# Two accumulating scatters per block without a wait for each other, and 256 spare rows, in a fused attention and mixture-of-experts kernel

## What was changed

A scatter of a block used to wait until the scatter issued just before it had landed. Now both scatters of block b wait only for the scatter of the other half of block b-1, and not for each other. The slots without a token of half 0 go to one set of 128 spare rows and those of half 1 to another, so two scatters in flight together never add to the same row; the host's index table, the tables' arithmetic, the rows' initial stores and the waits for these follow from that.

```diff
-    accd = nc.dram_tensor("accd", [T + 128, C], F32, kind="Internal").ap()
-    zsd = nc.dram_tensor("zsd", [SLOTS + 128, ZROW], I32, kind="Internal").ap()
+    accd = nc.dram_tensor("accd", [T + 256, C], F32, kind="Internal").ap()
+    zsd = nc.dram_tensor("zsd", [SLOTS + 256, ZROW], I32, kind="Internal").ap()
...
-            e.dma_start(out=zsd[SLOTS:SLOTS + 128, :], in_=zrow_slot(5)).then_inc(s_zi, 16)
-            e.dma_start(out=accd[T:T + 128, :], in_=zrow[:, 0:C].bitcast(F32)).then_inc(s_zi, 16)
+            for h in range(2):
+                r = SLOTS + h * 128
+                e.dma_start(out=zsd[r:r + 128, :], in_=zrow_slot(4 + h)).then_inc(s_zi, 16)
+                e.dma_start(out=accd[T + h * 128:T + h * 128 + 128, :],
+                            in_=zrow[:, 0:C].bitcast(F32)).then_inc(s_zi, 16)
...
         def scatter_o(e, b, h):
             e.wait_ge(s_ev, 2 * b + h + 1)
-            if h == 1 or b > 0:
-                e.wait_ge(s_sca[1 - h], 16 * (b + h))
+            if b > 0:
+                e.wait_ge(s_sca[1 - h], 16 * b)
             e.indirect_dma_start(
                 out=accd[:, :],
...
-            e.tensor_scalar(v1, v1, rtab_s[:, 113:114], None, ALU.subtract)
-            e.drain()
-            e.tensor_tensor(v1, v1, v2, ALU.mult)
-            e.drain()
-            e.tensor_scalar(zidx[:, :], tb[:, 520:520 + 2 * NB], rtab_s[:, 113:114], None, ALU.add)
+            e.tensor_tensor(v1, v1, bc_mid(rtab_s, 111, 113, NB), ALU.subtract)
+            e.drain()
+            e.scalar_tensor_tensor(v1, v1, float(-SLOTS), v2, ALU.add, ALU.mult)
+            e.drain()
+            e.scalar_tensor_tensor(zidx[:, :].rearrange("p (b h) -> p b h", h=2), v1, float(SLOTS),
+                                   bc_mid(rtab_s, 111, 113, NB), ALU.add, ALU.add)
...
-            e.memset(zrow_slot(5)[:, 513:515].bitcast(F32), -1.0)
-            e.tensor_copy(zrow_slot(5)[:, 512:513], idtab_s[:, 16:17])
+            for h in range(2):
+                e.memset(zrow_slot(4 + h)[:, 513:515].bitcast(F32), -1.0)
+                e.tensor_copy(zrow_slot(4 + h)[:, 512:513], idtab_s[:, 16 + h:17 + h])
```

More of the change, by code:

```diff
@@ L95, in build_core_program @@
     rtab_in = nc.dram_tensor("rtab", [128, RT_COLS], F32, kind="ExternalInput").ap()
-    idtab_in = nc.dram_tensor("idtab", [128, 17], I32, kind="ExternalInput").ap()
+    idtab_in = nc.dram_tensor("idtab", [128, 18], I32, kind="ExternalInput").ap()
     y_out = nc.dram_tensor("y", [T, C], F32, kind="ExternalOutput").ap()
     x1d = nc.dram_tensor("x1d", [T, C], F32, kind="Internal").ap()
-    accd = nc.dram_tensor("accd", [T + 128, C], F32, kind="Internal").ap()
-    zsd = nc.dram_tensor("zsd", [SLOTS + 128, ZROW], I32, kind="Internal").ap()
+    accd = nc.dram_tensor("accd", [T + 256, C], F32, kind="Internal").ap()
+    zsd = nc.dram_tensor("zsd", [SLOTS + 256, ZROW], I32, kind="Internal").ap()
     w1d = nc.dram_tensor("w1d", [NTAB, 4096], BF16, kind="Internal").ap()
@@ L168, in build_core_program @@
         rtab_s = es.enter_context(nc.sbuf_tensor("rtab_s", [128, RT_COLS], F32))
-        idtab_s = es.enter_context(nc.sbuf_tensor("idtab_s", [128, 17], I32))
+        idtab_s = es.enter_context(nc.sbuf_tensor("idtab_s", [128, 18], I32))
         rW_s = es.enter_context(nc.sbuf_tensor("rW_s", [128, CCH * E], F32))
@@ L412, in pool_program @@
                         in_=zrow_slot(t), in_offset=None).then_inc(s_zs[t % 6], 16)
-            e.wait_ge(s_zi, 32)
+            e.wait_ge(s_zi, 64)
             for i in range(6):
@@ L1152, in _host_consts @@
     rtab[:, 118] = p
-    idtab = (np.arange(17, dtype=np.int32)[None, :] * 128 + np.arange(128, dtype=np.int32)[:, None])
+    idtab = (np.arange(18, dtype=np.int32)[None, :] * 128 + np.arange(128, dtype=np.int32)[:, None])
     return {
```

## The computation

```python
x = x + _layernorm(attention(_layernorm(x), Wq, Wk, Wv, Wo))      # 16 heads, causal, ALiBi bias
x = x + _layernorm(ffn(_layernorm(x), ...))

def ffn(x, ...):                                  # E = 8 experts, TOP_K = 2, HF = 2048
    z = _layernorm(x, ln_g, ln_b)
    probs = softmax(z @ rW + rb)
    topv, topi = top_k(probs, 2)
    w = mask / sum(mask)                          # mask: the two chosen probabilities, else 0
    hid = gelu(einsum('bth,ehf->btef', z, W1) + b1)
    outs = einsum('btef,efh->bteh', hid, W2) + b2
    return x + sum(outs * w[..., None], axis=2)
```

## Baseline

| quantity | value |
|---|---|
| median of 3 runs | 2225.49 us (2224.68 to 2257.68) |
| profiled execution, its own time | 2227.97 us |
| its span on the slowest core (core 1) | 2226.1 us |
| spans of the 8 cores | 2211.3 to 2226.1 us |
| TensorE matmul busy | 1686.8 us, 76% |
| GpSimd busy | 396.0 us, 18% |
| DMA of the whole span | 376.11 MB, mean 169 GB/s |
| `accd<-ob,tokI` in the chain that ended last | 32% of the span |
| granted TensorE clock, 1500 to 1534 us | 1.00 |

### Its profile

How to read it: one execution, slowest core, us unless ns; L and a number is a source line. 1 busy time by engine, 2 the same in 40 slices (tenths; PEclk the granted TensorE clock), 3 DMA queues, 4 the chain that set the end, 5 groups by cost and what they waited for, 6 DMA issues and landing times.

```text
span 2226.1 us, 28443 instructions; the slowest of 8 cores (2211.3 to 2226.1 us)
## 1 busy us (share of the span) xinstructions
PE 1686.8 (76%) x8177; PEld 752.6 (34%) x8177; DVE 885.0 (40%) x2104; ACT 745.6 (33%) x1587; POOL 396.0 (18%) x401
## 2 busy tenths in 40 slices
PE   1399588889889889889654444999888999898920
PEld 0244233322111111111121213665555565555610
DVE  4533763253654655646455564211111111111108
ACT  0000026666656556556311211221212222212204
POOL 1000000000000000000001114433433433444210
PEclk9999775555555555555576556999999999999965
DMA  9619859999999970000453425999999999999977
GB/s 176 125 20 114 94 64 111 111 109 109 109 109 109 110 87 1 1 0 1 133 170 123 135 113 198 313 291 299 298 294 297 298 299 298 296 300 293 293 185 272
DMA packets 115938, 376.11 MB, mean 169 GB/s; under 512 B 8648, under 2 KB 50104, under 8 KB 92240
## 3 DMA queue, kind: packets, MB, share of 16 engines
q0 software_dynamic: 97504, 305.19, 66.0%
q1 hardware_dynamic: 18288, 69.10, 9.5%
HBM read 391.18 MB, written 125.70 MB: 232 GB/s over the span
## 4 chain that ended last, share of the span: by engine, by line
PE 42%; DMA 35%; DVE 9%; issue 5%; DVEq 4%; ACT 2%; ACTq 1%; SPq 0%; POOLq 0%; POOL 0%
DMA accd<-ob,tokI 32%; PE ps L543 14%; PE ps L528 13%; PE ps L479 5%; PE ps L602 4%; PE ps L495 3%; DMA xpp<-x 2%; DVE recf_s L913 2%; ACT slabs L700 2%; PE ps L510 1%; DVE x1t L972 1%; DVEq L997 1%; ACTq L731 1%; DVEq L766 1%; DVEq L769 1%
## 5 line engine op out<-in xcount | busy, mean ns | idle before, releaser
L700 ACT ACTIVATE slabs<-ps,alibi_s 128x512 bf16<-128x512 f32 (+2 forms) x896 | 451.9, 552 | 488.3 <-PE ps L528 487.1
L543 PE MATMUL ps<-slabs,vgD 128*65 128x512 bf16 (+2 forms) x836 | 334.9, 495 | 54.1 <-DVE slabs L945 54.0
L637 PE MATMUL ps<-zT,ring 128*128 128x256 bf16 x2944 | 342.0, 278 | 38.3 <-issue 19.7
L528 PE MATMUL ps<-qT,kT 64*128 64x512 bf16 (+2 forms) x896 | 330.5, 456 | 47.7 <-ACT slabs L700 40.5
L752 ACT ACTIVATE hid<-ps,b1g 128x256 bf16<-128x256 f32 x368 | 173.5, 474 | 559.9 <-PE ps L637 510.1
L656 PE MATMUL ps<-ring,hid 128*128 128x512 bf16 x1472 | 329.9, 386 | 7.5 <-DVE ob L1082 3.9
L637 PEld LDWEIGHTS ps<-zT,ring 128*128 128x128 bf16 x2944 | 272.3, 99 | 109.1 <-issue 45.3
L1082 DVE TENSOR_SCALAR ob<-ps,wsum 128x1024 f32<-128x1024 f32 x46 | 59.1, 1284 | 493.8 <-DMA accd<-ob,tokI 470.3
L945 DVE TENSOR_TENSOR slabs<-slabs,masks_s 128x512 bf16<-128x512 bf16 (+2 forms) x256 | 95.5, 383 | 323.1 <-ACT slabs L700 318.3
L913 DVE RECIPROCAL recf_s<-ps 1x512 f32<-1x512 f32 (+2 forms) x96 | 219.1, 2282 | 8.2 <-PE ps L543 5.8
L656 PEld LDWEIGHTS ps<-ring,hid 128*128 128x128 bf16 x1472 | 144.8, 99 | 184.5 <-issue 21.1
(11 more groups left out here) (153 smaller groups left out, 1084.3 us busy)
## 6 DMA issues: line engine op xcount, KB each, us to landing
w1d<-W POOLq DMA_DIRECT2D x32, 1024.0 KB, 38.6
w2d<-W POOLq DMA_DIRECT2D x32, 1024.0 KB, 38.7
xpp<-x SPq DMA_DIRECT2D x8, 1024.0 KB, 13.1
x0t<-x SPq DMA_DIRECT2D x16, 512.0 KB, 5.6
x1d<-x1t SPq DMA_DIRECT2D x16, 512.0 KB
accd<-accst SPq DMA_DIRECT2D x16, 512.0 KB, 3.1
x1T<-x1d SPq DMA_DIRECT2D x4, 2048.0 KB, 36.2
accT<-accd SPq DMA_DIRECT2D x8, 1024.0 KB, 15.7
```

Of the source, the lines that this page charges most:

```text
L528: e.matmul(PB[hp][:, 0:qw], lw, qT[r0:r0 + 64, pi * T + qs:pi * T + qs + qw], start=True, stop=True, tile_position=tile).then_inc(s_sc, 1)
L543: e.matmul(PB[2 + 2 * gpar + hp][0:mtop, 0:qw], stat, slabs[:, slot * 512:slot * 512 + qw], start=(k == 0), stop=(k == K - 1)).then_inc(s_ ...
L637: ins = e.matmul(PB[4 + fc % 2][:, 0:256], ring[slot][:, o:o + 128], zT[b % 2][:, cc * 256:(cc + 1) * 256], start=(cc == 0), stop=(cc == C ...
L700: e.activation(slabs[:, slot * 512:slot * 512 + qw], PB[hp][:, 0:qw], AF.Exp, bias=alibi_s[:, ac:ac + 1], scale=0.125).then_inc(s_ex, 1)
```

## Measured

The edit cost 1.3% of the run time.

The changed kernel took 2259.23 us (median of 21 runs) beside 2228.74 us for the kernel before: ratio 1.0128, with a 95% interval of 1.0102 to 1.0154. It is slower by 1.3%, where 0.7% faster (16 of 2225.5 us) was forecast. Run again on another chip beside the experiments it took 2254.13 us beside 2229.68 us, ratio 1.0125 (1.0076 to 1.0174).

What follows compares the result with a forecast made beforehand. The prediction took the full DMA queue, mostly expert weights, to bound the expert stage at 33.8 us per block. It subtracted 14 us for the tail and 2 for the stage: 2225.5 - 16 = 2209.5 us, between 2172 and 2236.

Steps and rivals of the forecast that it cites:

- The scatter chain is not the limit; the queue is.: Expert stage: software queue busy 100.4% at 297 GB/s, mostly expert weights; a scatter's 17.4 us landing is mostly time behind gathers.
- Scatters and gathers are only issued earlier, and queue longer.: Expert stage: the change removes no byte from the queue, so a block's period should stay near 33.8 us.
- the 24.9 us of the token rows: Expert stage: what TensorE lost to late token rows from 1400 to 2060 us; 0 to 5 us counted as recoverable.
- TensorE's own need of "some 32 us": Expert stage: the time per block towards which a block would fall if the scatter chain truly set the pace.
- the prediction's 33.8: Expert stage: 33.8 us per block of two scatters, from 39 scatters between 1400 and 2060 us; expected to stay.
- The end of the kernel: After TensorE's last matmuls: last scatter issued about 3 us later, landing near 2144; 18 us saved, 14 us taken.
- The 2 us counted for the stage: Expert stage: saving taken from TensorE's waits for late token rows, out of 0 to 5 us.
- two scatters in flight slow the queue: Expert stage: queue slowed by say 8%, 36.5 us per block, 59 us lost less 14: 2270 us; slower by over 2%: 0.05.
- The other rival: Expert stage: scatter chain sets the pace, blocks fall towards some 32 us, 2170 us; faster by over 2%: 0.12.

## Review

### Why the prediction was wrong

**The main cause.** The old wait for the scatter just issued had also held back everything behind it in GpSimd's program. Without it, on the cores that became the slowest, a scatter, the four gathers of W2, the second scatter and two token gathers follow each other with 0.27 us between them, and the later ones of this run of eight fall on the start of the next block's first product. On half of the cores GELUs start late from about the fourth issue of such a row on. In the changed kernel that came to 5.4 us per block on the two slowest cores (2.9 and 3.2 before, 4.1 and 4.2 with a block's first GELU counted), TensorE waited for them within the first product, and a block took 34.7 to 35.0 us there against 33.1 to 33.4 on cores without late starts. Moving these issues into the second product, with the scatters still free of each other, brought the time back to a ratio of 1.0001 to the kernel before (interval 0.9971 to 1.0031), as did putting the old wait back with the 256 spare rows kept (0.9988, interval 0.9962 to 1.0014). Halving the bytes of the weight gathers (one run, with half of the weights left out) left the two slow cores at 34.9 and 35.4 us per block while the four cores without late starts fell to 29.0: the amount of data is not what the slow cores wait for.

Long runs of issues are not new. The kernel before issued a scatter and four W2 gathers, waited for the scatter (12.7 us in one block), then issued a run of eight: a scatter, two token gathers, the biases and four W1 gathers. What changed on the slow cores is which issues stand together and where they fall: 4.8 issues per block that are the fourth or later of a run stand in the first product, against 2.4 and 2.7 before. With the issues moved into the second product their runs were longer still (13 in a row in over half of the blocks of three of the four cores that show late starts), and the time was that of before: where a run falls decides.

Two thirds or more of the loss is clock. On the two slow cores a block grew by 1.5 and 1.6 us over the kernel before; TensorE's idle time grew only by 0.5 and 0.3 us of it (3.4 to 4.0 and 3.6 to 3.9). The rest, 0.9 and 1.2 us, is matmuls of the first product that took longer: the granted clock stood at the lower level, 1.2 GHz, for 3.6 and 4.4 us per block against 1.0 and 1.2 before, after first products in which TensorE had idled for late GELUs. These profiles come from two chips.

**"The scatter chain is not the limit; the queue is."** Borne out. With one wait for a scatter per block instead of two, cores without late starts kept 297 GB/s, a queue busy 100.1% of the time and the same period. It is not a clean test, since a chain is left: on core 0 the second scatter of a block took 26.3 us to land (the first 17.4, as before), and with the 6.9 us between the two issues this too makes 33.2 us, of a block of 33.4. That the landing follows the queue, as the forecast had read it, is seen with half of the bytes: 6.8 and 11.5 us.

**"Scatters and gathers are only issued earlier, and queue longer."** This is the step that failed. The prediction counted bytes and treated the moment of an issue as free. On some cores the moment at which GpSimd issues, and how many issues stand in a row then, decides how soon ScalarE starts after TensorE. The trace of before had it: in the first products of core 1 TensorE's waits were 19.7 us put to "issue" (nothing that the profile shows) and 14.8 us put to ScalarE, on core 7 71.4 us in all, and the prediction took up only the 24.9 us of the token rows.

**TensorE's own need of "some 32 us" per block.** Mis-sized: with half of the bytes and no late starts a block took 29.0 us. So before the change a core had 33 - 29 = 4 us of slack per block (33.1 us by the GELUs of core 1; the prediction's 33.8 came from 39 scatters in 660 us), and late starts of 2 to 4 us hid in it. At 5.4 us they no longer fit. Cores 0 to 3 of the changed kernel also had 2.6 to 3.2 us per block at 1.2 GHz, after waits for token rows; with half of the bytes they had none in 20 blocks, and cores 5 and 7 had 4.1 and 5.0 us.

**The end of the kernel.** Right in kind, too large in size. 14 us were forecast for the shorter end; cores without late starts ended about 5 us earlier. In their timeline (core 0 of the changed kernel) the load of the sums begins 19.5 us after TensorE's last matmul (2151.12 less 2131.65), against 28.7 before on core 1, so the end itself gave 9 us; where the other 4 went is not shown:

```profile
2117.89 13.76 PE L659 MATMUL ps<-ring,hid 128*128 128x512 bf16 x62 [1.14 <-ACT hid L755]
2122.22 1.28 DVE L1087 TENSOR_SCALAR ob<-ps,wsum 128x1024 f32<-128x1024 f32 x1 [19.48 <-DMA accd<-ob,tokI]
...
2133.77 1.28 DVE L1087 TENSOR_SCALAR ob<-ps,wsum 128x1024 f32<-128x1024 f32 x1 [10.28 <-DMA accd<-ob,tokI]
2139.15 1.28 DVE L1087 TENSOR_SCALAR ob<-ps,wsum 128x1024 f32<-128x1024 f32 x1 [4.09 <-DMA accd<-ob,tokI]
...
2151.12 4.47 SPq L333 DMA_DIRECT2D accT<-accd  x8
```

The last two evictions still wait for scatters of the block before, since each half's buffer is single; the prediction had let them go as soon as TensorE was through. The 2 us counted for the stage, out of late token rows, did not come: cores 0 to 3 waited 59 to 64 us for them, cores 2 and 3 before 63 and 56.

**The rival "two scatters in flight slow the queue", priced at 2270 us.** Its time was near the outcome and its mechanism wrong: cores with both scatters in flight (together for some 10.5 us in each of 20 blocks) and no late starts moved 297 GB/s, as before. That the time came near is luck. The other rival, a scatter chain that sets the pace and 2170 us once it is cut, did not come either, but the chain was only halved.

**Early and late cores.** In the changed kernel core 6 moved 306 GB/s and core 7 284 between 1400 and 2060 us, core 4 307 and core 5 288, all four with late starts (3.7 to 4.1 us on the even, 5.4 on the odd cores). The Trainium skill, "HBM Reference", section Specifications (TRN2), says that the two cores of a pair share the bandwidth of one memory. The trace agrees: the two pairs sum to 590 and 595 GB/s (590 and 594 in the kernel before), and an even core that gets what its partner no longer asks for ended 20 us earlier than before. That gain is lost for the metric, which takes the slowest core.

**What stays open.** Over the profiles used here, a GELU that could start while GpSimd was at the first to third issue of a row came 0.10 to 0.29 us late on average, one from the fourth issue on 0.9 to 2.6 us. Why the fourth is open (the mean rises over the fourth, fifth and sixth, 0.7, 1.2 and 1.8 us, and in the first profile of the changed kernel some late starts came from the second or third issue on), and so is why only some cores show it: the four cores of one half of the chip in the profiles of all eight kernels run afterwards, three of the four pairs in the first profiles of the kernel before and of the changed one. Open too are why odd cores have more of it than even ones, and what physically makes a start late. One reading is that TensorE is not slow but its notice is. In the profile of the first run, core 1, the two halves of a second product are evicted 5.08 us apart:

```profile
1522.81 13.97 PE L659 MATMUL ps<-ring,hid 128*128 128x512 bf16 x64
...
1531.88 1.28 DVE L1087 TENSOR_SCALAR ob<-ps,wsum 128x1024 f32<-128x1024 f32 x1 [5.50 <-remote]
...
1536.96 1.28 DVE L1087 TENSOR_SCALAR ob<-ps,wsum 128x1024 f32<-128x1024 f32 x1 [3.80 <-PE ps L659]
```

The second half, 32 of the 64 matmuls, takes 13.97 / 2 = 6.98 us, so the first was done by 1529.8 and VectorE heard of it 2.1 us later, behind a run of five issues. This was seen, not tested. Nearly all cores with late starts also lack some semaphore records in their profile (core 4 of the kernel before has 351 of 369 updates of the first product's semaphore; the cores without late starts have all 369, in one case 368), so a part of the recording in it can't be ruled out; the runs whose traces were not kept show the same early and late cores. Whether it is the issues or the packets that they set off is open too: with half of the bytes the number of packets stayed. That being in a row is what counts rests on those averages by place and on one kernel in which GpSimd filled memory between the issues: its late starts fell to 0.4 to 0.5 us per block, but it took 2493.01 us (ratio 1.12), since each pause waited for transfers to land, so its time says nothing on the cause.

### What to carry to other kernels

A wait that looks like pure loss can be what spaces an engine's DMA issues; before taking it away, look at what stands behind it in the same program and at which stage of the other engines the freed issues will fall. Where DMA sets the pace, compute has slack that hides such delays, and the size of the slack (33 us against 29 here) says how much more of them fits. With cores in pairs look at each core: here the mean over the cores stayed (2218.2 us against 2219.4, means of the cores' medians) and the slowest lost 1.3%.

### What the runs showed of the hardware

- GELUs fed by TensorE started 0.9 to 2.6 us late on average once four or more indirect DMAs had been issued by GpSimd in a row, 0.10 to 0.29 us with fewer, on some cores of a chip and on none of the others in the same execution.
- A drain of GpSimd behind indirect DMAs ended only when these had landed: 1623.0 us against a landing at 1622.5, and 1635.1 against 1635.0.
- Two cores of a pair kept 590 to 595 GB/s between them whichever way it was divided (297 and 297, 306 and 284, 307 and 288).
- With two scatters in flight, issued 6.9 us apart into one busy queue, the first landed 17.4 us after its issue and the second 26.3 us (medians of core 0, changed kernel).
